# Matmuls of a constant tile, into banks not in use, at places where TensorE waits before the first MoE block

## The diff under test

A helper `keep_busy(n, bank)` issues n matmuls of the 128x128 f32 tile of ones by itself, into the first 128 columns of a bank that holds nothing then. Nothing reads them. It is called at 20 points of TensorE's list, 61 matmuls in all: 14 ahead of the scores of unit 0; one in each of the 8 heads of `max_scores(0, h)` before the projection (5 and 3 heads); 3 ahead of `reciprocals(0)`; 2 after each of 8 heads of `prob_scores(1, ...)`; 6 ahead of `mix_back(0)`; 14 ahead of the waits for the stacked DMAs of batch 1. Three waits are moved to or added at earlier points (`sdem_ok`, `khi_ok`, `kparts_ok`).

```diff
--- before.py
+++ after.py
@@ -593,6 +593,13 @@
 
             PAUSE = (2,) + (2 * RING - 1,) * (U - 1)
 
+            def keep_busy(n, bank):
+
+                for _ in range(n):
+                    mm(PB[:, bank, 0:P], ones[:, :], ones[:, :], start=True, stop=True)
+
+            pe.wait_ge(s["sdem_ok"], 1)
+            keep_busy(14, SMALL)
             pe.wait_ge(s["kones"], 1)
             pe.wait_ge(s["qst_ld0"], 16 * PARTS)
             pe.wait_ge(s["kst_ld0"], 16 * PARTS)
@@ -600,12 +607,13 @@
             pe.wait_ge(s["yc_ok"], B)
             for h in range(GROUP + 1):
                 max_scores(0, h)
+                keep_busy(1, SMALL)
                 project(1, "qk"[h // NT], (5, 7)[h // NT], (h % NT,))
-            pe.wait_ge(s["sdem_ok"], 1)
             pe.wait_ge(s["identb_ok"], 1)
             max_rows(0)
             for h in range(GROUP + 1, H0):
                 max_scores(0, h)
+                keep_busy(1, 6)
                 project(1, "k", 7, (h % NT,))
 
             pe.wait_ge(s["vaug_b"], 1)
@@ -631,22 +639,29 @@
             values(0, 1)
             max_scores(1, 7)
             denominators(0)
+            pe.wait_ge(s["khi_ok"], B)
+            pe.wait_ge(s["kparts_ok"], B)
+            keep_busy(3, 7)
             reciprocals(0)
             max_rows(2)
             project(1, "v", 6)
             attn_out(0)
             keys(0)
             pe.wait_ge(s["nm_ld2"], 16 * TU)
-            prob_scores(1, range(0, 2 * H0))
+            for h in range(H0):
+                prob_scores(1, (2 * h, 2 * h + 1))
+                keep_busy(2, 7)
             pe.wait_ge(s["K2_ok"], 1)
             values(1, 0)
             pe.wait_ge(s["oraw_ok"], NG + 1)
             values(1, 1)
             denominators(1)
 
+            keep_busy(6, 7)
             mix_back(0)
             mix_out(0)
             reciprocals(1)
+            keep_busy(14, 7)
             pe.wait_ge(s["qst_ld1"], 16 * PARTS)
             pe.wait_ge(s["kst_ld1"], 16 * PARTS)
             pe.wait_ge(s["nmT_ok"], 3)
```

## What the kernel has to compute

```python
x = x + L0_ffn(L0_cond(x, cond))                 # attention: softmax(q k^T * scale) v, 8 heads of 16
# layer 1
kx = modulated_linear(x, s)                      # per token: 16 heads of 8, q = k = v = kx
A = softmax(kx @ kx^T / sqrt(8)); out = modulated_linear(A @ kx)
combine_w = top-2 of softmax(out @ Wg + bg), normalised
for e in range(8):
    output += (gelu(out @ W1[e] + b1[e]) @ W2[e] + b2[e]) * combine_w[e]
x = x + output
```

## Baseline

| | before |
|---|---|
| time, median of 3 runs | 287.38 us |
| time of the profiled execution | 286.79 us |
| its span | 285.0 us |
| TensorE matmul busy | 233.0 us (82%) x1657 |
| VectorE busy | 186.3 us (65%) |
| ScalarE busy | 133.5 us (47%) |
| GpSimd busy | 73.7 us (26%) |
| mean granted clock of TensorE | 0.856 |

### Its profile

How to read it: one execution, slowest core, us unless ns; L and a number is a source line. 1 busy time by engine, 2 the same in 40 slices (tenths; PEclk the granted TensorE clock), 3 DMA queues, 4 the chain that set the end, 5 groups by cost and what they waited for, 6 DMA issues and landing times.

```text
span 285.0 us, 4275 instructions
## 1 busy us (share of the span) xinstructions
PE 233.0 (82%) x1657; PEld 180.2 (63%) x1657; DVE 186.3 (65%) x341; ACT 133.5 (47%) x283; POOL 73.7 (26%) x49
## 2 busy tenths in 40 slices
PE   3948222869988787799889997988999979999995
PEld 3446121424454146586765995776599869998995
DVE  3553998888966772677979259796925888570212
ACT  1312001026723722335686664578666785557440
POOL 4499999920003100003000074000006600000000
PEclk9975555555995579669999999999999999999999
DMA  6801970000007089000000000000000000000000
GB/s 174 351 0 27 121 73 0 2 2 1 0 2 291 6 105 116 2 0 2 2 1 2 2 0 18 2 3 0 2 2 1 3 18 0 2 0 22 0 2 18
DMA packets 5746, 9.83 MB, mean 35 GB/s; under 512 B 790, under 2 KB 4958, under 8 KB 5470
## 3 DMA queue, kind: packets, MB, share of 16 engines
q1 hardware_dynamic: 5726, 9.56, 16.3%
HBM read 5.84 MB, written 0.52 MB: 22 GB/s over the span
## 4 chain that ended last, share of the span: by engine, by line
PE 55%; DVE 22%; ACT 9%; issue 4%; DMA 4%; POOL 3%; SPq 2%; DVEq 0%; ACTq 0%; POOLq 0%
PE PB L588 15%; PE PB L453 6%; PE PB L568 5%; DVE nmax L990 4%; PE PB L570 4%; PE PB L569 4%; PE PB L481 4%; PE PB L471 4%; DMA qst<-parts 3%; DVE pT L960 3%; PE PB L434 3%; ACT pT L783 3%; POOL early L216 3%; ACT hT L847 2%; SPq L278 2%
## 5 line engine op out<-in xcount | busy, mean ns | idle before, releaser
L847 ACT ACTIVATE hT<-PB,early_in 128x256 f32<-128x256 f32 x128 | 51.0, 473 | 32.7 <-PE PB L570 32.3
L588 PE MATMUL PB<-w,hT 128*128 128x128 f32 x512 | 63.0, 276 | 0.0
L588 PEld LDWEIGHTS PB<-w,hT 128*128 128x128 f32 x512 | 60.2, 192 | 0.4
L990 DVE TENSOR_REDUCE nmax<-PB 128x1 f32<-128x512 f32 x64 | 40.6, 684 | 9.7 <-PE PB L453 9.4
L568 PE MATMUL PB<-x2h,w1h 128*128 128x256 f32 x128 | 42.1, 329 | 2.7 <-ACT hT L847 2.4
L783 ACT ACTIVATE pT<-PB 128x512 f32<-128x512 f32 x64 | 35.1, 595 | 12.3 <-PE PB L471 12.0
L453 PE MATMUL PB<-kst,qst 96*128 96x512 bf16 x64 | 26.9, 482 | 13.5 <-ACT early L760 7.1
L569 PE MATMUL PB<-x2l,w1h 128*128 128x256 f32 x128 | 36.8, 288 | 0.0
L570 PE MATMUL PB<-x2h,w1l 128*128 128x256 f32 x128 | 36.8, 287 | 0.0
L1127 DVE SCALAR_TENSOR_TENSOR xT<-PB,comb,xT 128x128 f32<-128x128 f32 x48 | 14.6, 346 | 28.8 <-PE PB L588 28.5
L471 PE MATMUL PB<-qst,kst 99*128 99x256 bf16 x128 | 26.7, 326 | 7.7 <-ACT pT L783 7.5
(11 more groups left out here) (143 smaller groups left out, 342.5 us busy)
## 6 DMA issues: line engine op xcount, KB each, us to landing
hT<-in_w SPq DMA_DIRECT2D x1, 2048.0 KB, 10.5
w<-in_w SPq DMA_DIRECT2D x1, 2048.0 KB
qst<-parts SPq DMA_DIRECT2D x12, 128.0 KB, 5.0
kst<-parts SPq DMA_DIRECT2D x12, 128.0 KB, 5.9
late_in<-in_late SPq DMA_DIRECT2D x1, 718.0 KB, 6.5
xT<-in_xT SPq DMA_DIRECT2D x2, 256.0 KB, 4.1
out<-xT SPq DMA_DIRECT2D x4, 128.0 KB, 1.8
early_in<-in_early SPq DMA_DIRECT2D x1, 278.5 KB, 3.1
```

The source lines that it names most:

```text
L588: last = mm(PB[:, OUTB[e], t * P:(t + 1) * P], hT[:, k % RING, f, t * P:(t + 1) * P], w2[:, e, f, :], start=(f == 0), stop=(f == FT - 1))
L847: go(hT[:, k % RING, f, :], PB[:, HIDB + f // 2, (f % 2) * UT:(f % 2 + 1) * UT], ACT.Gelu_apprx_tanh, bias=early_in[:, EARLY["b1"]][:, e * ...
L990: v_.tensor_reduce(nmax[:, u, i, h:h + 1], PB[:, MAXB + n % 2, :], AX.X, ALU.max, negate=True).then_inc(s["smax_red"], 1)
```

## Timing with the edit

Run time went down by 1.1%.

The kernel after took 285.75 us (median of 4 runs, 282.55 to 287.93) against 287.52 us before (4 runs, 287.08 to 287.82). The ratio is 0.989, with a 95% interval of 0.984 to 0.9939; the comparisons leave out two runs as disturbed, this one of 287.93 us and one of 288.80 us in the first experiment. Without it the median after is 285.11 us, 2.4 us under the kernel before. The gain is small, at most 1.6% at the far end of the interval, but the interval lies clear of 1. The profiled execution took 285.11 us, its span is 283.3 us.

What follows compares the result with a forecast made beforehand. The path was taken to alternate between TensorE, VectorE's maxima and the exponentials, later bound by VectorE and GpSimd, then batch 1's DMAs. Terms: -1.0 + 2.5 + 0.5 - 0.3 + 1.7 = 3.4 us saved, 284.0 us, range 281.2 to 287.2.

Steps and rivals of the forecast that it cites:

- the 1.7 us of the first MoE block: First MoE block: it starts at full clock and VectorE no longer waits 1.70 us for the keys; 1.7 us saved.
- 2.5 us from an earlier return of the clock: Scores of unit 0: full clock ten microseconds earlier, near 60 us; some 2.5 us come back before 83 us.
- My 4.7 us for them: Pause ahead of the scores of unit 0: the 14 matmuls take 4.7 us of the 7.08 us gap, costing nothing.
- The fillers between the heads: Between the scores of heads 0 to 3: fillers on the path at low clock, 3 x 0.34 = 1.0 us lost.
- my way to the other side: Short gaps hold the clock down until about 70 us, fillers are paid in full: 289 us; slower by over 0.2%: 0.13.
- The three before the reciprocals: At 83 us: three fillers hide behind ScalarE's copy and save perhaps 0.5 us in the attention output and keys.
- The exponentials: Beside the exponentials: fillers fit at full clock, at half clock stretch a pair from 1.30 to 1.5 us; 0.3 us lost.
- The last 20 end before the DMAs of batch 1 land: Ahead of the first MoE block: the last 20 fillers end before the DMAs of batch 1 land.

Runs made afterwards that it cites:

- the first experiment: The kernel after with only the 14 matmuls ahead of the scores of unit 2 kept, the other 47 left out: 286.46 us, ratio 0.9927 to the kernel before.

## Review

### Why the prediction was right, and where it was wrong

I forecast 284.0 us, 3.4 us saved, with a range of 281.2 to 287.2; measured were 285.75 us, 1.8 us saved. The direction is right and the time lies in the range. Of the five terms of the sum one held, the 1.7 us of the first MoE block, and the measured gain is that term alone. The other four were to give 1.7 us together; at the end of the attention ahead of the first MoE block, at 100 us, the two kernels stand level. The main one of these, 2.5 us from an earlier return of the clock, failed; the others were mis-sized.

**The main cause: the 14 matmuls of the constant tile in the pause before the scores of unit 2.** They keep TensorE at full clock (2.4 GHz) when the first MoE block begins. Before, TensorE had no matmul for 3.30 us up to 115.76 us and then worked at half clock until about 126.7 us; VectorE stood 1.70 us waiting for the keys, which it took at 127.12 us. After, they are taken at 125.39 us without a wait. With these 14 alone and the other 47 left out, the kernel took 286.46 us against 288.61 us of the kernel before beside it, ratio 0.9927 (0.9893 to 0.996; that median stands at the edge of two groups of runs, so the size of the ratio is loose), and the first down projection of the MoE block began 2.06 us earlier than before. With all but these 14 the pause and the half clock were back, and that projection began 0.49 us later than before, the time 287.33 us (ratio 0.9968, 0.9933 to 1.0003; by the time alone a gain of the other fillers of up to 0.7% is not excluded). The stretch from the scores of unit 2 to that projection shows it best: 17.14 to 17.16 us in the traces of three kernels with the 14 (all fillers, the 14 alone, all but the 8 between the heads), 19.10 us before and 18.97 us without them. In the fourth kernel with them, the one with 26 matmuls in the first pause, the clock fell at 118.4 us and the stretch took 18.60 us. I had put 1.7 us on this term; 1.73 us were measured. The rest of TensorE's gain there stays hidden, as forecast, behind the gate's small operations on VectorE (gate probabilities at 120.8 us in both traces, expert weights at 123.4 us in both).

**What the other 47 did: a gain and a loss that cancel.** From the start of the values of unit 0 to the end of the last scores of unit 1, TensorE stayed at full clock after, where before it was at half from 85.7 us on: 22.2 us against 23.6, a gain of 1.37 us. The values of unit 0 had begun 1.35 us late. That the two sum to nothing is luck: with the 8 matmuls between the heads left out, the loss is gone and the gain stays (the first down projection at 131.85 us, against 133.12 with all and 134.86 before). Which of the fillers in this stretch hold the clock up was not run.

**The step that failed: full clock from near 60 us, with 2.5 us back before 83 us.** The clock did rise early, at 43 us, behind the first 14 fillers. But these ran at full clock at their end, took 4.59 us of the pause and left 2.74 us empty; the clock fell at 50.1 us and came back at 74.0 us, later than the 72.1 us of before. I had priced the 14 at half clock and looked only at whether they fit, not at what stays empty behind them. My 4.7 us for them met the 4.59 us by luck: I divided the time of a row of projections by its records, and one f32 matmul leaves two, so such a projection took 0.67 us at half clock and 0.37 at full, not 0.34 and 0.18. The constant tile in a row takes 0.43 us a matmul at half clock and 0.22 at full (3.13 us for 14), and the 14 ran partly at each. With 26 in their place the clock was full until 57 us and the values of unit 0 began 2.62 us earlier. The size that I expected to come back is real, but it needs the pause closed; and even then the clock fell at 57.0 us, after a pause of 2.29 us up to 56.75 us in which VectorE splits the maxima, and stayed at half until 70.6 us. How long the clock stays low differs between executions of the same list: in the kernel that lacks only the last 14, with 2.29 us left empty, it was low from 47.8 to 51.2 us, full until 58.1 us and low again until 75.1 us.

**The fillers between the heads: 1.0 us paid for heads 0 to 3.** Mis-sized in place and price. The maxima of head 3 were complete at 54.9 us in both traces: what the fillers cost there, the full clock up to 50 us gave. The loss came at heads 5 to 7, where each filler was paid with 0.43 us in the chain of waits at half clock, not 0.34: a head took 2.12 us against 1.69 us without it. That is 1.29 of the 1.35 us; the later return of the clock adds 0.3 us, and heads 5 to 7 had begun 0.23 us earlier (59.71 against 59.94 us). Without the 8 fillers of these places the kernel took 283.85 us (ratio 0.9846, 0.98 to 0.9893) and the first down projection began 1.27 us earlier than with them. Half of my way to the other side, fillers paid at half clock while nothing is given back, thus happened in this stage, for 1.35 us.

**The three before the reciprocals: 0.5 us.** Mis-sized, the mechanism right. From the end of ScalarE's copy of the reciprocals to the end of the keys of unit 0 TensorE's part took 89.15 - 83.36 = 5.79 us before, when the clock fell at 85.7 us, and 89.34 - 84.70 = 4.64 us after, at full clock: 1.15 us. The timeline after shows the fillers fitting in the pause, and the keys' matmuls at 0.71 us against 1.22 us before:

```profile
83.59 0.92 PE L599 MATMUL PB<-ones 128*128 128x128 f32 x6
84.75 0.66 PE L501 MATMUL PB<-late_in,rbc 128*128 128x128 f32 x4 [0.24 <-ACT rbc L805]
...
88.61 0.71 PE L522 MATMUL PB<-wk,y 128*128 128x128 f32 x4 [0.70 <-DVE y L1034]
```

**The exponentials: 0.3 us lost.** Nothing was lost: the clock was full there, and of the 1.37 us won from the values of unit 0 to the last scores of unit 1, 1.15 are those of the attention output and keys, so that this stage gave about 0.2 us. I had its end set by VectorE and GpSimd, then by the DMAs of batch 1, whatever the clock. The chain of waits runs over VectorE there, but the DMAs are issued when the last scores of unit 1 end, and a lead at the values of unit 0 reaches that point: it is 22.2 us behind them in the four traces with these fillers, wherever the values begin.

**The last 20 end before the DMAs of batch 1 land.** The scores of unit 2 begin as the last filler ends, at 115.96 us, 15.9 us after the last scores of unit 1; without the 14 it was 15.9 us as well. So they just fit, and the chain of waits already runs through them. They would not fit for long: in the kernel with 26 fillers in front, TensorE's list with them in it sets that start, 17.5 us after the last scores of unit 1.

Summed over the marks: +1.35 us at the values of unit 0, back to 0.0 at 100 us, +0.20 us at the scores of unit 2, -1.74 us at the first down projection, and a span of 283.3 against 285.0 us.

**Why the times after spread.** The 4 runs of the kernel after lie between 282.55 and 287.93 us, those of before within 0.74 us. Their mean granted clocks go with them: 282.55 us at 0.927, 285.11 at 0.916, 286.40 at 0.910, 287.93 at 0.899. By the traces the clock turned at another moment in kernels whose work up to there is the same: behind the first fillers it rose at 43.2, 42.1 and 44.4 us in three kernels with the same 14. The Trainium skill says this of the clock gate, in "TensorE: Matmul & The Clock Gate", section "What's actually happening": the same kernel shows a different number of slow matmuls from run to run. These traces agree. Which turn made the run of 282.55 us fast was not profiled and stays open. The kernel before spread too where it ran 19 times beside the experiments, in two groups about 1.7 us apart (286.4 to 287.71 and 288.61 to 289.22 us). A late turn of the clock cost 1.6 us in two traces of other kernels, which would suit that step; no run of the upper group was profiled, so this is not shown.

### What to carry to other kernels

Matmuls put into a pause pay when what follows the pause is bound by TensorE, when they fill it to its end, and when they are shorter than what it waits for; price them at full clock to see what they leave empty. Put between matmuls that are already back to back they are paid in full, 0.43 us each here at half clock, and are the part of such a change to take out first: without them this kernel is the fastest of the six profiled by its span (282.0 us). Judge it by marks along the path and by the clock of each stretch, since the ends of the runs also hold turns of the clock that have nothing to do with it.

### What the runs showed of the hardware that was not expected

- The clock came back between 1.4 and 3.6 us after the first of the matmuls of the constant tile (40.5 to 43.2 us in the kernel after), while the scores and projections of unit 0, back to back from 59.9 us on but for 0.30 us, ran at half clock for 12 us in the kernel before, until it rose at 72.1 us. What in the mix of matmuls makes that difference was not isolated.
- The clock also fell where TensorE had hardly waited. In the kernel with 26 fillers it fell at 118.4 us after pauses of at most 0.27 us since 115 us, and in the one with the last 14 alone at 120.1 us. The Trainium skill, in "TensorE: Matmul & The Clock Gate", section "HAM oscillation — how this bites in real kernels", ties the slow clock of its kernel to long waits for DMAs between groups of matmuls. The pause of 3.30 us before 115.76 us and its removal agree with that; no such wait stood ahead of these two falls.
- Late in two traces, those of the kernels with the last 14 alone and with all but the last 14, inside the second half of the MoE work, the clock was at half for 3.4 us, shown here by the windows of the kernel with all but the last 14:

```profile
232.00:236.00 4.00, 2.19 (x17) 2.03 (x16) 3.90 (x4) 3.60 (x8) 0.00 (x0) 0.94 0.00 0
...
235.00:239.00 4.00, 4.00 (x23) 4.00 (x23) 1.86 (x3) 1.57 (x4) 0.00 (x0) 0.57 0.00 0
```

In these two traces 141.45 and 141.52 us lie between the first down projection and the last group of them, in the other four 139.79 to 139.89 us: such a turn costs 1.6 us of the end, as much as the whole gain of the change.
